# A transformer block with routed experts: the shared batches divided five and three around the experts

**Profile.** One profiled execution on the slowest core, in us unless ns is written; L12 is line 12 of the kernel. 1 busy time (PEld: TensorE's weight loads), 2 busy tenths in 40 slices (PEclk: granted clock), 3 DMA queues, 4 the chain that ended last, 5 costly groups with the idle time before them and its releaser, 6 DMA issues. The chain is left out here.

```text
span 858.6 us, 16352 instructions
## 1 busy us (share of the span) xinstructions
PE 749.4 (87%) x5617; PEld 568.7 (66%) x5619; DVE 523.3 (61%) x1158; ACT 401.7 (47%) x777; POOL 357.3 (42%) x658
## 2 busy tenths in 40 slices
PE   2588999999999999999887587989689999999996
PEld 1355566565765656666453467868589999988885
DVE  6267677687776778766670358544535454556666
ACT  3116656556565465645556222433446556632231
POOL 4305338274372834625375113757600000065665
PEclk9879899999999999999988878999879999999998
DMA  5659367484665837467121222877655465365654
GB/s 147 243 214 313 126 202 256 154 291 148 234 210 186 283 124 266 153 229 240 55 64 51 87 73 84 290 249 238 217 172 162 159 194 172 122 200 174 206 164 140
DMA packets 99316, 156.52 MB, mean 182 GB/s; under 512 B 7600, under 2 KB 75184, under 8 KB 95024
## 3 DMA queue, kind: packets, MB, share of 16 engines
q1 hardware_dynamic: 93104, 138.84, 48.2%
q0 software_dynamic: 6144, 16.79, 5.9%
HBM read 85.08 MB, written 70.25 MB: 181 GB/s over the span
## 5 line engine op out<-in xcount | busy, mean ns | idle before, releaser
L609 DVE TENSOR_REDUCE neg_max<-ps_w 128x1 f32<-128x512 f32 (+3 forms) x352 | 201.1, 633 | 67.1 <-PE ps_w L711 67.0
L546 ACT ACTIVATE probs<-ps_w 128x512 f32<-128x512 f32 x320 | 167.4, 610 | 33.5 <-PE ps_w L724 32.6
L408 POOL TENSOR_TENSOR pool_scratch<-minus_half 1x1 f32<-1x1 f32 x190 | 34.8, 183 | 263.7 <-ACT probs L546 223.5
L1067 POOL DMA_INDIRECT srow<-yg_dram,slots x64 | 63.9, 999 | 168.2 <-DMA yg_dram<-y 136.1
L438 POOL TENSOR_SCALAR_AFFINE_SELECT probs<-probs 128x256 f32<-128x256 f32 (+1 forms) x224 | 93.7, 429 | 0.0
L1053 POOL DMA_INDIRECT xg_dram<-srow,slots x64 | 66.6, 1040 | 53.6 <-DVE slots L1218 27.4
L735 PE MATMUL ps_w<-probs,v_aug 128*32 128x512 f32 (+3 forms) x1024 | 80.5, 457 | 5.9 <-POOL probs L438 5.8
L191 PE MATMUL ps_f<-stacks 128*128 128x512 f32 x176 | 72.6, 413 | 13.5 <-DVE xT_lo_f L1236 6.8
L1084 ACT ACTIVATE silu<-ps_f 128x512 f32<-128x512 f32 (+1 forms) x48 | 28.5, 594 | 101.8 <-PE ps_f L193 101.8
L192 PE MATMUL ps_f<-xT_lo_f,stacks 128*128 128x512 f32 x176 | 70.9, 403 | 0.0
L193 PE MATMUL ps_f<-stacks 128*128 128x512 f32 x176 | 70.6, 401 | 0.0
(11 more groups left out here) (164 smaller groups left out, 1838.3 us busy)
## 6 DMA issues: line engine op xcount, KB each, us to landing
qk_dram<-projected SPq DMA_DIRECT2D x96, 256.0 KB, 4.2
stacks<-qk_dram SPq DMA_DIRECT2D x16, 1024.0 KB, 5.9
xg_dram<-zeros SPq DMA_DIRECT2D x20, 512.0 KB, 10.6
srow<-xg_dram SPq DMA_DIRECT2D x40, 256.0 KB, 2.8
q_st<-qk_dram SPq DMA_DIRECT2D x8, 1024.0 KB, 4.8
k_st<-qk_dram SPq DMA_DIRECT2D x8, 1024.0 KB, 8.3
projected<-experts SPq DMA_DIRECT2D x16, 384.0 KB, 4.4
yg_dram<-projected SPq DMA_DIRECT2D x20, 256.0 KB, 2.2
```

Of the source, the lines that this page charges most:

```text
L408: ticks = Ticks(pool, pool_ticks, lambda: pool.tensor_tensor(out=pool_scratch[:, 0:1], in0=minus_half[0:1, 0:1], in1=minus_half[0:1, 0:1], ...
L546: act.activation(probs[:, g, p * PAIR + half * BANK:p * PAIR + (half + 1) * BANK], ps_w[:, plan.bank(kind, which, half), :], ACT.Exp).then ...
L609: dve.tensor_reduce(out=neg_max[u][:, qt, first:first + len(heads)], in_=bank[:, 0:len(heads) * width].rearrange("p (h n) -> p h n", h=len ...
L1067: pool.indirect_dma_start(out=back[:, m % TB, c, :], out_offset=None, in_=yg_rows, in_offset=bass.IndirectOffsetOnAxis(ap=slots[:, c, n:n ...
```

**Old kernel.**

| stretch of the profile before, or row | what it shows |
|---|---|
| 530 to 612 us, shared batches in front | TensorE busy 72.5 of 82 us |
| TensorE's waits from 515 to 616 us | 6.6 us for the product `h` on VectorE, 4.4 us for a split `xT` |
| 612 to 626 us | busy 5.59 of 14 us, granted clock 0.72 |
| 626 to 752 us, experts | busy 118.9 of 126 us, granted clock 0.98 |
| 775 to 845 us, shared batches behind | busy 70.0 of 70 us, granted clock 1.00 |
| gathers, 64 | median 3.2 us from issue to landing |
| one addition of gathered rows on VectorE | 0.48 us |
| last matmul, and end of the span | 850.2 us, 858.6 us |

**Reference program.**

```python
def _L0_ffn_ref(...):
    shared = silu(x @ shared_w_gate.T) * (x @ shared_w_up.T) @ shared_w_down.T   # width 704
    shared = shared * sigmoid(x @ shared_gate_w.T)
    probs = softmax(x @ gate_w.T)
    rw, sel = top_k(probs, 2)
    rw = rw / rw.sum(axis=-1, keepdims=True)
    ...
    g, h = split(einsum('nd,edf->nef', x, w_gate_up), 2)                         # expert width 128
    expert_out = einsum('nef,efd,ne->nd', silu(g) * h, w_down, combine)
    return expert_out + shared
x = x + _L0_attn_ref(_layernorm(x), ...)
x = x + _L0_ffn_ref(_layernorm(x), ...)
```

**Modification.** Five shared batches run in front of the experts and three behind. The expert weights are loaded and split in four batches (4 each) instead of three (5, 5 and 6). The first two pairs of sorted rows are loaded, transposed and split within the fifth batch, ahead of its down projection. Behind the experts every gathered row has a place of its own in the room that the experts' weights took, so a gather no longer waits for an addition. VectorE adds the gathered rows tile by tile between the steps of the three batches, in the numbers of `TILES_BESIDE`; the last four tiles are added to the input before the last down projection is. The final store goes in two parts.

```diff
--- before.py
+++ after.py
@@ -827,10 +827,18 @@
-HALF = B // 2
-PER = E // HALF
-assert PER % 2 == 0 and PER == TB
-EXPERTS_FROM = [0, 0, 5, 10, 16]
+FIRST = 5
+PARITY = B // 2
+EXPERTS_FROM = [0, 0, 4, 8, 12, 16]
+TILES_BESIDE = {5: (0, 1, 1, 1, 1, 1, 3), 6: (1, 1, 2, 1, 2, 1, 2), 7: (1, 2, 1, 1, 2, 1, 2)}
+
+def tiles_beside(b, j):
+    counts = [n for batch in range(FIRST, B) for n in TILES_BESIDE[batch]]
+    first = sum(counts[:7 * (b - FIRST) + j])
+    return range(first, first + TILES_BESIDE[b][j])
@@ -881,12 +889,15 @@
-    back = srow[:, :, :, :].rearrange("p a (t c) d -> p (a t) c d", c=2)
+    spent = ex[:, :, :, :].bitcast(f32).rearrange("p e two n -> p (e two n)")
+    back = spent[:, 0:2 * NT * D].rearrange("p (m c d) -> p m c d", m=NT, c=2)
+    loaded = spent[:, 2 * NT * D:2 * NT * D + (B - 1) * TB * D].rearrange("p (b t d) -> p b t d", b=B - 1, t=TB)
...
+    sums_of = [y1[:, :, :], stage[:, :, :].rearrange("p two n -> p (two n)")[:, 0:TB * D].rearrange("p (t d) -> p t d", t=TB), x1]
@@ -924,13 +936,13 @@ two_halves
-        for start, half in ((0, first_half), (HALF, second_half)):
+        for start, end, half in ((0, FIRST, first_half), (FIRST, B, second_half)):
...
-            for b in range(start, start + HALF):
-                half(b, b < start + HALF - 1)
+            for b in range(start, end):
+                half(b, b < end - 1)
@@ -979,6 +991,11 @@ sync, first_half
+            if not more:
+                for par in range(2):
+                    sp.wait_ge(scattered[par], SCATTERS * PARITY)
+                for n in range(FOUR):
+                    load_pair(n, n)
             sp.wait_ge(y_done, TB * (b + 1))
             sp.dma_start(item(y1_v, b), x1[:, :, :]).then_inc(x1_left, 16)
@@ -1000,36 +1017,46 @@ sync, second_half
         def load_y1(b):
-            sp.dma_start(y1[:, :, :], item(y1_v, b)).then_inc(y1_in, 16)
+            sp.wait_ge(x1_left, 16 * (b + 1))
+            sp.dma_start(loaded[:, b], item(y1_v, b)).then_inc(y1_in[b], 16)
...
-            sp.wait_ge(both_added, 2 * TB * (b - HALF) + TB)
-            sp.dma_start(item(out_v, b - HALF), y1[:, :, :]).then_inc(result_out, 16)
+            for j in range(FT + 1):
+                for m in tiles_beside(b, j):
+                    old, t = divmod(m, TB)
+                    if t == TB - 1:
+                        sp.wait_ge(both_added, m + 1)
+                        sp.dma_start(item(out_v, old), sums_of[old % 2]).then_inc(result_out[old % 2], 16)
+                        if old + 2 < FIRST:
+                            load_y1(old + 2)
             if more:
-                sp.wait_ge(result_out, 16 * (b - HALF + 1))
-                load_y1(b - HALF + 1)
-            sp.wait_ge(both_added, 2 * TB * (b - HALF + 1))
-            sp.dma_start(item(out_v, b), x1[:, :, :]).then_inc(x1_left, 16)
+                sp.wait_ge(y_done, TB * (b + 1))
+                sp.dma_start(item(y1_v, b), x1[:, :, :]).then_inc(x1_left, 16)
+            else:
+                for first in range(0, TB, 2):
+                    sp.wait_ge(y_done, TB * b + first + 2)
+                    sp.dma_start(item(out_v, b)[:, first:first + 2], x1[:, first:first + 2, :]).then_inc(x1_left, 16)
@@ -1053,19 +1080,17 @@ gpsimd
         for m in range(NT):
-            pair, r = divmod(m, 2 * TB)
-            n = pair * TB + r if r < TB else (pair + HALF) * TB + r - TB
             if m >= TB:
-                pool.wait_ge(both_added, m - TB + 1)
+                pool.wait_ge(gathered[m % TB], 32 * (m // TB))
             for c in range(2):
-                pool.indirect_dma_start(out=back[:, m % TB, c, :], out_offset=None, in_=yg_rows,
-                                        in_offset=bass.IndirectOffsetOnAxis(ap=slots[:, c, n:n + 1], axis=0)).then_inc(gathered[m % TB], 16)
+                pool.indirect_dma_start(out=back[:, m, c, :], out_offset=None, in_=yg_rows,
+                                        in_offset=bass.IndirectOffsetOnAxis(ap=slots[:, c, m:m + 1], axis=0)).then_inc(gathered[m % TB], 16)
@@ -1274,25 +1300,29 @@ vector, shared
                 split_xT(b + 1)
+            elif b < FIRST:
+                for par in range(2):
+                    lower_x(par, par)
+            beside(FT)
             dve.wait_ge(x1_in, 16 * (b + 1))
             for t in range(TB):
                 dve.wait_ge(down_ready, b * 2 + (t // 2 + 1))
...
@@ -1336,31 +1366,31 @@ vector, second_half
+            def add_old(j):
+                for m in tiles_beside(b, j):
+                    old, t = divmod(m, TB)
...
+                    add_first(m)
+                    add_second(m)
+                if j == FT and not more:
+                    dve.wait_ge(x1_in, 16 * B)
+                    for m in range(NT - TB, NT):
+                        add_first(m)
+                    for m in range(NT - TB, NT):
+                        add_second(m)
+                    dve.wait_ge(both_added, NT)
             shared(b, more, add_old)
-            dve.wait_ge(y_done, TB * (b + 1))
-            m = (b - HALF) * 2 * TB + TB
-            for t in range(TB):
-                add_first(m + t, t, b * TB + t, x1)
-            for t in range(TB):
-                add_second(m + t, t, b * TB + t, x1)
@@ -1410,8 +1440,11 @@ tensor, shared
             if more:
                 transpose_xn(b + 1)
+            elif b < FIRST:
+                for par in range(2):
+                    transpose_x(par, par)
             pe.wait_ge(y_done, b * TB)
@@ -1483,17 +1516,14 @@ tensor, tiles
         def tiles():
-            pe.wait_ge(xT_split, HALF * DK)
-            for par in range(2):
-                transpose_x(par, par)
-            pe.wait_ge(h_done, HALF * FT)
-            pe.wait_ge(y_done, HALF * TB)
+            pe.wait_ge(h_done, FIRST * FT)
+            pe.wait_ge(y_done, FIRST * TB)
             pe.wait_ge(w_split, E)
             pe.wait_ge(routed, 1)
             fours_loop(pe, four_pairs)
```

More of the change, by code:

```diff
@@ L829 @@
 SLOTS = MOE_TILES * P
-HALF = B // 2
-PER = E // HALF
-assert PER % 2 == 0 and PER == TB
-EXPERTS_FROM = [0, 0, 5, 10, 16]
+FIRST = 5
+PARITY = B // 2
+EXPERTS_FROM = [0, 0, 4, 8, 12, 16]
+TILES_BESIDE = {5: (0, 1, 1, 1, 1, 1, 3), 6: (1, 1, 2, 1, 2, 1, 2), 7: (1, 2, 1, 1, 2, 1, 2)}
+assert sum(sum(v) for v in TILES_BESIDE.values()) == NT - TB
+def tiles_beside(b, j):
+    counts = [n for batch in range(FIRST, B) for n in TILES_BESIDE[batch]]
+    first = sum(counts[:7 * (b - FIRST) + j])
+    return range(first, first + TILES_BESIDE[b][j])
 def ffn_views(stacks, projected, w_lo):
@@ L907, in build_ffn @@
     m_down, m_y = sem("m_down"), sem("m_y")
-    gathered = [sem(f"gathered{n}") for n in range(4)]
+    gathered = [sem(f"gathered{n}") for n in range(TB)]
     consts_done, consts_raw, args_ready, exps_ready = sem("consts_done"), sem("consts_raw"), sem("args_ready"), sem("exps_ready")
@@ L911, in build_ffn @@
     routing_steps, slots_ready, routed = sem("routing_steps"), sem("slots_ready"), sem("routed")
-    y1_in, first_added, both_added, result_out = sem("y1_in"), sem("first_added"), sem("both_added"), sem("result_out")
+    first_added, both_added = sem("first_added"), sem("both_added")
+    result_out, y1_in = [sem(f"result_out{n}") for n in range(2)], [sem(f"y1_in{b}") for b in range(B - 1)]
     rows = lambda d: d.rearrange("(b t p) d -> b p t d", p=P, t=TB)
@@ L1002, in tiles @@
         def tiles():
-            for par in range(2):
[L1004 to L1008, removed]
+            sp.wait_ge(xT_ready, DK * FIRST)
+            load_xn(FIRST)
             fours_loop(sp, four_pairs)
@@ L1011, in tiles @@
                 sp.wait_ge(moe_out[n], 4 * TILE_PAIRS)
-            load_y1(0)
         def load_y1(b):
-            sp.dma_start(y1[:, :, :], item(y1_v, b)).then_inc(y1_in, 16)
+            sp.wait_ge(x1_left, 16 * (b + 1))
+            sp.dma_start(loaded[:, b], item(y1_v, b)).then_inc(y1_in[b], 16)
         def second_half(b, more):
             load_x1(b)
-            load_next_xn(b, more)
-            sp.wait_ge(both_added, 2 * TB * (b - HALF) + TB)
-            sp.dma_start(item(out_v, b - HALF), y1[:, :, :]).then_inc(result_out, 16)
-            if more:
-                sp.wait_ge(result_out, 16 * (b - HALF + 1))
-                load_y1(b - HALF + 1)
-            sp.wait_ge(both_added, 2 * TB * (b - HALF + 1))
-            sp.dma_start(item(out_v, b), x1[:, :, :]).then_inc(x1_left, 16)
+            if b == FIRST:
+                load_y1(0)
+                load_y1(1)
+            else:
+                load_y1(b - 1)
+            load_next_xn(b, more)
+            for j in range(FT + 1):
[6 more added lines that the diff above has]
+                            load_y1(old + 2)
+            if more:
+                sp.wait_ge(y_done, TB * (b + 1))
+                sp.dma_start(item(y1_v, b), x1[:, :, :]).then_inc(x1_left, 16)
+            else:
+                for first in range(0, TB, 2):
+                    sp.wait_ge(y_done, TB * b + first + 2)
```

(64 more changed lines are left out.)

**After the run.** New time over old: 1.010, so slower.

The kernel became slower: 868.39 us, the median of ten runs, against 860.08 us of the kernel before, also of ten. The ratio is 1.010, with a 95% interval of 1.0077 to 1.0122. The profiled execution took 868.91 us, with a span of 867.2 us, 8.6 us over the span before.

A forecast was written before the change was run, and what follows sets the result against it. TensorE bounds the front, the gathers become the bound behind the experts: first expert product near 645, first gather 771, last gather near 852.5, span end near 862; with the median 2.7 us over the span, 864 us, range 852 to 872.

The forecast's parts named there:

- The hole is filled, and TensorE's gain behind is lost to the gathers: Batch five fills TensorE's 8.41 us idle before the experts; about 14 us won at TensorE's end are lost to gathers.
- The steps of the gathers: Behind the experts on GpSimd: 63 steps at 1.29 us each take 81.5 us, the last gather starting near 852.5.
- The tail from the last gather's issue: End of the span: landing about 3.2 us, five or six additions of 0.48 us, last store some 3 us.
- TensorE behind the experts: Three batches behind the experts need only some 75 us of TensorE, which would finish near 846.
- The start of the experts: First expert product near 645, after batch five of about 26.3 us, two transposes (2.2 us) and a 1.3 us wait.
- The pause before the first expert product: Behind the fifth batch, TensorE waits 1.3 us for the batch's last additions.
- From the first expert product to the first gather: Expert stage: 122.5 us to the last store, issued at 767.5, then 3.3 us to the first gather at 771.
- The way to the other side: Weights over four batches remove most of TensorE's 11 us front waits, gathers step at 1.25 us; time about 850 us.
- The early transposes: Transposes and splits moved into batch five take 2.7 us, from 624.41 to 627.12, out of the experts' start.

**Why the prediction was right in its mechanism and short in its size.**

The main cause of the slower time: the work behind the experts has two lengths, TensorE's and the gathers', and moving a batch to the front shortens only the first. GpSimd issues 64 gathers, and from the first to the last they took 82.6 us here, and 82.6 to 83.4 us in all four kernels with 64 gathers and a place for every row. With four batches behind the experts and the rest of the change kept TensorE needed longer than that, 95.6 us from the first gather to its last matmul, and the gathers were hidden: the last was issued 12 us before that matmul ended. With three batches TensorE was done at 853.1 us while the last gather was issued at 858.07 and landed by 860.77, where VectorE stopped waiting; the span ended at 867.2. With only half the gathers and VectorE's work the same the kernel took 854.54 us instead of 868.39, and from the first gather to the end of the span 80.4 us instead of 91.7. With four batches behind, all gathers and the rest of the change kept, it took 855.90.

Halving the gathers halves their data too, so this run alone does not tell their issue from their transfer. The profile of the kernel after does: GpSimd goes from one gather to the next after 0.30 us of issue without waiting for a landing, and behind the experts the gathers take 29.4% of the 16 DMA engines' time. The Trainium skill's page "Perfetto Trace Analysis", in its section "What 'DMA-bound' means", counts as one kind of bound the sequencer of the issuing engine that is solid with DMA slices, whose profiled window is descriptor generation and not the movement of data. The trace agrees with both halves: slices of mostly 0.95 us, with only those 0.30 us between them, and a median of 3.7 us from issue to landing.

Step by step:

- **The hole is filled, and TensorE's gain behind is lost to the gathers.** Right. It was the main line of the prediction, with a last gather at 852.5 and an end at 862 in the span; they were 858.07 and 867.2. The size that it gave this, about 14 us won at the end of TensorE's work, does not come out of its own figures: TensorE finishing at 846 would be about 5 us sooner than before. Measured, TensorE finished at 853.1, later than before. Nor were the gathers of the kernel before at their own pace: GpSimd waited three times, for 4.1 to 5.6 us, until an addition had freed a place, and issued the last at 850.01.
- **The steps of the gathers.** Forecast 81.5 us for 63 steps, measured 82.57. The tail from the last gather's issue was forecast as 9.5 us and was 9.1; that it fits is in part luck, as the landing took 2.7 us and not 3.2, and the additions 3.8 and not 2.4 to 2.9, since those of the last batch's products came behind them.
- **TensorE behind the experts.** Forecast 75 us from the first gather to its last matmul, measured 77.6: VectorE's wait for a gather delayed a store and with it the load of the last batch's tokens, for which TensorE waited 3.7 us. The gathers, not TensorE, set the end.
- **The start of the experts.** This is the term that was mis-sized: the first expert product was forecast near 645, and came at 648.69. (The forecast's own terms, 616.0 for the end of the fourth batch, 26.3 for the fifth, 2.2 for its transposes and 1.3 for the pause behind it, add up to 645.8.) The step that failed is that the fourth batch was taken to end at 616.0 as before. It ended 2.65 us later, at 618.65: it had been the last batch of its stage, with 26.2 us, and now, with a fifth behind it, took 29.3. It also loads and transposes the next batch's tokens, the first of its weights are split 0.7 us later in the batch (TensorE waited 2.43 us for VectorE, not 1.77), and part of it ran at the lower clock, for a mean of 0.94. Of three more profiled executions with five batches in front, the one whose clock stayed at 1.00 in this batch had it in 27.2 us, the two others, at 0.94, in 29.2 and 29.7; so, as an estimate from these lengths, some 2 us go with the lower clock and the longer wait ahead of it, and 1 us with the batch being no longer the last. It stayed at 29.2 us with the weights put back into three batches, so their spread is not what lengthened it. The pause before the first expert product was 2.21 us, not 1.3, while the fifth batch with its transposes took 27.8 us, 0.7 less than the two terms for it.
- **From the first expert product to the first gather.** Forecast 126, measured 126.8; the late start was carried to the end. That the end hangs on the start was shown by taking the weights out of the fifth batch: the stages in front were 3.84 us shorter, and the time was 4.1 us less.
- **The way to the other side**, that the spread of the weights removes most of TensorE's waits in front. It did not happen. TensorE still waited 2.71, 2.43 and 1.20 us for `h` in the three last batches of the front, and its wait for a split `xT` was 4.4 us as before. In each of the three the first weights are loaded only after the store of the batch before; with no weights in the fifth batch its wait was gone.
- **The early transposes.** Forecast as a saving of the 2.7 us at the start of the experts. With the loads, transposes and splits of the first two pairs put back behind the fifth batch the kernel took 3.9 us more.

So the forecast was 2.7 us slower than before and the measurement 8.3 us slower; the chances gave a time slower by over 0.5% no more than one within 0.5%. The end of the span came 5.2 us later than forecast: 3.7 from the start of the experts, 0.8 up to the first gather, 1.1 from the gathers' steps, less 0.4 in the tail. Whether the five-to-three split could pay if the gathers were faster is not settled: with half the gathers it took 854.54 us, and the four-to-four split with all of them 855.90, with ratios to the kernel before of 0.9953 and 0.9949 whose intervals overlap.

**What to carry to other kernels.**

When work is moved from one side of a barrier to the other, write down every engine's length on the side that is left, not only the busiest engine's: what was hidden behind it becomes the bound, and here it was 64 issues of 1.3 us. A hole is worth what it saves at the end: moving a batch to fill 8.4 us of idle TensorE cost 12.5 us, while the unassuming half of the change (a place for every row, additions woven between the steps, the final store in two parts) is faster than the kernel before by itself, at a ratio of 0.9949. And the last batch of a stage can be shorter than the others, because it prepares no next one; a batch put behind it makes it an ordinary one. Here it grew from 26.2 us to 27.2 at the full clock, and to over 29 where the clock fell as well.

**What the runs showed of the hardware.**

TensorE's granted clock fell after one short wait and not after another. The view by stretches of the kernel after (busy time of each engine, then the granted clock, the DMA share and GB/s) shows it behind the wait of 2.43 us that ended at 603.28:

```profile
600.00:605.00 5.00, 2.57 (x10) 1.75 (x9) 3.34 (x5) 3.58 (x6) 0.98 (x2) 0.94 0.77 265
605.00:610.00 5.00, 5.00 (x22) 4.09 (x21) 3.41 (x6) 3.02 (x5) 3.82 (x4) 0.71 0.90 295
```

The mean of 0.71 is a mixture of the two levels, 1.2 and 2.4 GHz: cut finer, the granted clock was 0.50 from 604.5 to 607 and 1.00 from 608 on. In the slow part a matmul of 512 columns is shown with 0.63 us instead of 0.40. The fall came about a microsecond after the engine had started again. In the kernel before, the stretch from 570 to 580 us, with a wait of 3.46 us, kept a granted clock of 1.00:

```profile
570.00:575.00 5.00, 2.13 (x10) 1.38 (x8) 1.02 (x2) 1.85 (x3) 0.03 (x1) 1.00 0.95 329
575.00:580.00 5.00, 4.14 (x17) 3.08 (x18) 3.88 (x6) 3.61 (x6) 3.43 (x4) 1.00 0.79 259
```

In four profiled executions with five batches in front, the mean clock of the fourth batch was 0.94, 0.94, 0.94 and 1.00, its length 29.25, 29.20, 29.70 and 27.20 us, and TensorE's wait for VectorE in it 2.43, 2.65, 3.10 and 1.93 us.
